# Layer 0 of a two-layer graph network re-staged, and spectral products written over their input in SBUF

## What was changed

In `phase_a`: the taps are loaded once in four pairs, 128 partitions wide, split into high and low, stored as three copies in DRAM (`taps_s`), and read back already stacked; the spectra are made four and five steps later (at `i - 6` and `i - 7` where it was `i - 2`), and stored five steps later. The tanh of the gate stays in PSUM, and `mix` reads het from PSUM. One `pow` on POOL makes both the degree's norm and the layernorm's rstd. x1 is a scalar_tensor_tensor. The order of calls in each step is new. In `phase_product`: y is written over x's slot in `x_spec`, the filters have three buffers of two slots each where they had two, and y is stored at `i - 7` where it was `i - 5`. The inputs' layout of the taps changes on the host.

```diff
 phase_a
 SP
-                    for copy in range(3):
-                        sp.dma_start(gr[copy * 2 * TAPS:(copy + 1) * 2 * TAPS, r]..., taps[:, bass.ts(i, 4 * P)])
+                    if n % TB == 0:                                   # TB = 4
+                        sp.dma_start(tr[:, :], here.rearrange("o p c -> (o p) c")).then_inc(s_tr, 16)
 ...
+                    if n % TB == 0:                                   # live(4)
+                        reached(sp, s_tl, m + 1)
+                        for copy, part in enumerate((th, tl, th)):
+                            sp.dma_start(here[:, copy]..., part[:, :].bitcast(F32)).then_inc(s_ts, 16)
+                if live(6):
+                    reached(sp, s_ts, 48 * (m + 1))
+                    sp.dma_start(gs[:, r]..., here...[:, at_step]).then_inc(s_gs[r], 16)
-                piece = n % 8 - 4
-                if 0 <= piece < PIECES and live(5 + piece):
+                piece = n % 8 - 1
+                if 0 <= piece < PIECES and live(10 + piece):
 ...
 ACT
-                    nc.scalar.activation(gh[:, :, :], gr[:, (n - 1) % RING], ACT.Copy).then_inc(s_gh, 1)
+                if live(1) and n % TB == 1:
+                    nc.scalar.activation(th[:, :], tr[:, :], ACT.Copy).then_inc(s_th, 1)
 ...
-                    nc.scalar.activation(var_eps[:, :], mv[:, v, :, 1], ACT.Identity, bias=eps[:, 0:1]).then_inc(s_ve, 1)
-                    nc.scalar.activation(gate[:, u], ps_g[:, :, :], ACT.Tanh, scale=0.5).then_inc(s_gate, 1)
+                    nc.scalar.activation(ps_g[:, :, :], ps_g[:, :, :], ACT.Tanh, scale=0.5).then_inc(s_gate, 1)
 ...
 DVE
+                    nc.vector.scalar_tensor_tensor(sums_eps[:, v, 2:4], mv[:, v, :, 1], 1.0, eps[:, :], ALU.mult, ALU.add).then_inc(s_ve, 1)
-                    nc.vector.scalar_tensor_tensor(gd[:, :, :], gate[:, v], 1.0, diff[:, :, :], ALU.add, ALU.mult).then_inc(s_gd, 1)
+                    nc.vector.scalar_tensor_tensor(gd[:, :, :], ps_g[:, :, :], 1.0, diff[:, :, :], ALU.add, ALU.mult).then_inc(s_gd, 1)
-                    nc.vector.scalar_tensor_tensor(mix[:, v], gd[:, :, :], 0.5, het[:, v],
+                    nc.vector.scalar_tensor_tensor(mix[:, v], gd[:, :, :], 0.5, ps_hh[:, 2 * v:2 * v + 2, D:2 * D],
-                        last = nc.vector.tensor_scalar(x1[:, u, b], y[:, u, b], mv[:, u, b, 0:1], rstd[:, u, b:b + 1], ...)
+                        last = nc.vector.scalar_tensor_tensor(x1[:, u, b], y[:, u, b], mv[:, u, b, 0:1],
+                                                              roots[:, u, 2 + b:3 + b].to_broadcast([P, D]), ...)
-                    nc.vector.scalar_tensor_tensor(gs[:, v], gh[:, :, :].bitcast(F32), mk[0:ROWS, 2:3], gr[:, (n - 1) % RING], ...)
+                if live(1) and n % TB == 1:
+                    nc.vector.tensor_tensor(tl[:, :], tr[:, :], th[:, :].bitcast(F32), ALU.subtract).then_inc(s_tl, 1)
 ...
 PE, the calls of one step
-  deg, hom(i-3), spectra(0), project(0), spectra(1), project(1), spectra(2), transpose(i-7), gate, spectra(3)
+  deg, project(0), spectra(i-7, 3), hom(i-3), spectra(i-6, 0), project(1), spectra(i-6, 1), transpose(i-7), gate, spectra(i-6, 2)
-                    reached(pe, s_gate, p2)                           # ahead of the gate product
+                    reached(pe, s_gd, p2)
 DVE, the calls of one step
-  deg_eps, y, diff, stats, gd, aggr, mix, x1, gs, fl
+  deg_eps, y, stats, aggr, diff, sums_eps, gd, mix, x1, fl, (tl)
 POOL, the calls of one step
-  norm, xl, al, res, rstd
+  roots (norm and rstd in one pow), xl, res, al
 phase_product
-        w = sb("w", [P, BUFS // 2, KD, CHUNKS, 2, 2, CW])
+        w = sb("w", [P, PAIRS, KD, CHUNKS, 2, 2, CW])                 # PAIRS = 3
-        y = sb("y", [P, BUFS, 2, D])
+        def place(s):
+            return x_spec[:, :, bass.ds(s, 1)].rearrange("p c o r g -> p c (o r g)")
-                    reached(sp, s_wl, i - BUFS + 2)
+                    reached(sp, s_wl, i - 2 * PAIRS + 2)
-                if live(5):
+                if live(7):
-                        reached(act, s_out[b], (turns(k, u, 3) - 1) * 16)
-                    nc.scalar.activation(y[:, b], ps[:, b, 0], ACT.Copy).then_inc(s_yc, 1)
+                    nc.scalar.activation(place(s), ps[:, b, 0], ACT.Copy).then_inc(s_yc, 1)
```

More of the change, by code:

```diff
@@ L49, in pipeline, with phase_a @@
         step(i, i % unroll, i // unroll, lambda s, i=i: 0 <= i - s < units)
-def phase_a(nc, G, x_n, x_t, adj_t, w0, b_t, masks, x1_t, taps, dft_w, w_spec):
+def phase_a(nc, G, x_n, x_t, adj_t, w0, b_t, masks, x1_t, taps, taps_s, dft_w, w_spec):
     pairs = G // 2
@@ L62, in phase_a @@
     PL = L // PIECES
+    TB = 4
+    TC = 2 * TAPS * TB * 4 * P // P
     with ExitStack() as ctx:
@@ L84, in phase_a @@
         at = sb("at", [P, RING, 2, P])
-        xn = sb("xn", [P, 2, 2, D])
+        xn = sb("xn", [P, RING, 2, D])
         xh = sb("xh", [P, 2, KD, 2 * P], F32R)
@@ L91, in phase_a @@
         fl = sb("fl", [P, 2, 2, D], F32R)
-        deg_eps = sb("deg_eps", [P, 2])
-        norm = sb("norm", [P, 2, 2])
+        sums_eps = sb("sums_eps", [P, 2, 4])
+        roots = sb("roots", [P, 2, 4])
         het = sb("het", [P, 2, 2, D])
-        gate = sb("gate", [P, 2, 2, D])
         diff = sb("diff", [P, 2, D])
@@ L103, in phase_a @@
         stats = sb("stats", [P, 2, 6])
+        eps = sb("eps", [P, 2])
         mv = sb("mv", [P, 2, 2, 2])
[L105 to L108, removed]
+        neg_half = sb("neg_half", [P, 4])
         x1 = sb("x1", [P, 2, 2, D])
@@ L114, in phase_a @@
         dw = sb("dw", [ROWS, GW], F32R)
-        gr = sb("gr", [ROWS, RING, 4, P])
-        gh = sb("gh", [ROWS, 4, P], F32R)
-        gs = sb("gs", [ROWS, 2, 4, P], F32R)
+        tr = sb("tr", [P, TC])
+        th = sb("th", [P, TC], F32R)
+        tl = sb("tl", [P, TC], F32R)
+        gs = sb("gs", [ROWS, RING, 4, P], F32R)
         spec = sb("spec", [P, 2, L, CW])
@@ L130, in phase_a @@
         s_wl = sem("weights_low")
-        s_in = [sem(f"x_adj_taps_loaded{b}") for b in range(RING)]
-        s_xn = [sem("x_nodes_loaded0"), sem("x_nodes_loaded1")]
+        s_in = [sem(f"x_adj_loaded{b}") for b in range(RING)]
+        s_xn = [sem(f"x_nodes_loaded{b}") for b in range(RING)]
         s_xh = sem("x_high")
@@ L157, in phase_a @@
         s_ve = sem("var_eps_done")
-        s_rstd = sem("rstd_done")
         s_x1 = sem("x1_done")
-        s_tr = sem("transposed")
+        s_xp = sem("transposed")
         s_x1t = sem("x1t_copied")
         s_out = [sem("x1t_stored0"), sem("x1t_stored1")]
-        s_gh = sem("taps_high")
-        s_gs = sem("taps_stacked")
+        s_tr = sem("taps_loaded")
+        s_th = sem("taps_high")
+        s_tl = sem("taps_low")
+        s_ts = sem("taps_stored")
+        s_gs = [sem(f"taps_stacked{b}") for b in range(RING)]
         s_gm = sem("spectra_made")
@@ L193, in step @@
                     sp.dma_start(at[:, r], adj_t[:, bass.ts(i, 2 * P)].rearrange("p (b m) -> p b m", b=2)).then_inc(s_in[r], 16)
-                    reached(sp, s_gs, i - RING + 1)
-                    for copy in range(3):
-                        sp.dma_start(gr[copy * 2 * TAPS:(copy + 1) * 2 * TAPS, r].rearrange("p c k -> p (c k)"),
-                                     taps[:, bass.ts(i, 4 * P)]).then_inc(s_in[r], 16)
+                    if n % TB == 0:
+                        m = k * (UNROLL // TB) + n // TB
+                        here = taps[bass.ds(m, 1)]
+                        reached(sp, s_tl, m)
+                        sp.dma_start(tr[:, :], here.rearrange("o p c -> (o p) c")).then_inc(s_tr, 16)
@@ L198, in step @@
                 if live(4):
                     p = i - 4
-                    reached(sp, s_res, p - 1)
-                    sp.dma_start(xn[:, u], x_n[:, bass.ts(p, 2 * D)].rearrange("p (b d) -> p b d", b=2)).then_inc(s_xn[u], 16)
-                piece = n % 8 - 4
-                if 0 <= piece < PIECES and live(5 + piece):
[L205 to L208, removed]
+                    reached(sp, s_res, p - RING + 1)
@@ L209, in step @@
+                if 0 <= piece < PIECES and live(10 + piece):
+                    q = i - 10 - piece
+                    half = (n - 10 - piece) % 16 // 8
+                    reached(sp, s_gw, 4 * (q + 1))
+                    sp.dma_start(w_spec[bass.ds(2 * k - 2 + half, 1), :, piece * PL:piece * PL + PL].rearrange("o p d c -> (o p) d c"),
                                  spec[:, half, piece * PL:piece * PL + PL]).then_inc(s_spec[half], 16)
@@ L213, in step @@
                     sp.dma_start(x1_t[:, :, bass.ts(p, 2 * P)], x1t[:, v]).then_inc(s_out[v], 16)
-            pipeline(sp, pairs, STAGES + 2, step, unroll=UNROLL)
+            pipeline(sp, pairs, 10 + PIECES, step, unroll=UNROLL)
             for u in range(2):
@@ L236, in f_high, with spectra_out @@
                         reached(act, s_hom, p2 - 1)
-                        reached(act, s_norm, p2 + 1)
+                        reached(act, s_root, p2 + 1)
```

(97 more changed lines are left out.)

118 lines of the change are left out of this document (55 added, 63 removed).

## The program it belongs to

```python
# layer 0, for each of 128 graphs of 128 nodes and 256 channels
norm  = (adj.sum(-1) + 1e-6) ** -0.5
f_hom = (adj @ ((x @ theta) * norm)) * norm
f_het = x @ W_h
gate  = sigmoid(x @ W_t + b_t)
x = layernorm(x + elu(gate * f_hom + (1 - gate) * f_het))
# layer 1, the part that bears on the change
h = relu(bn(conv1d(x, conv1_w, width 1)))
h = bn(conv1d(h, conv2_w, width 17, padding 8))     # along the nodes
# then relu(h + x), a similarity message pass, a GRU cell, and layernorm(x + ...)
```

## The kernel as it stood

| | us |
|---|---|
| median of three runs | 2074.39 (2072.35 to 2077.55) |
| the profiled execution, its own time | 2074.34 |
| its span | 2072.6 |
| PE busy | 1900.2 (92%) |
| DVE busy | 1508.9 (73%) |
| ACT busy | 1149.6 (55%) |
| POOL busy | 509.2 (25%) |

### Profiler output for the unedited kernel

The page is one execution under the profiler, slowest core; times in us unless marked ns, Lnnn a source line. Parts: engine busy times, 40 slices in busy tenths (PEclk is TensorE's granted clock), DMA queues, the critical chain, the costliest instruction groups (busy, mean ns, idle before and its releaser), DMA issues.

```text
span 2072.6 us, 36523 instructions
## 1 busy us (share of the span) xinstructions
PE 1900.2 (92%) x11046; PEld 1662.2 (80%) x11046; DVE 1508.9 (73%) x2960; ACT 1149.6 (55%) x2174; POOL 509.2 (25%) x438
## 2 busy tenths in 40 slices
PE   6888888888599979994999999999999999999997
PEld 5777778787499968883788888888888888888886
DVE  5999899799466666764777777777777777777774
ACT  6887788688366666663444444444444444444442
POOL 5887678587344400000000000000000000000000
PEclk9999999899799989996899999999999999999998
DMA  4655666565533277885122121212121221212110
GB/s 139 211 203 197 215 218 214 177 214 195 179 98 101 81 232 252 266 257 184 51 83 79 65 91 51 95 47 95 47 95 65 78 85 58 95 47 95 65 42 21
DMA packets 175099, 263.23 MB, mean 127 GB/s; under 512 B 13406, under 2 KB 125764, under 8 KB 170788
## 3 DMA queue, kind: packets, MB, share of 16 engines
q1 hardware_dynamic: 175012, 262.27, 37.6%
HBM read 174.14 MB, written 88.08 MB: 127 GB/s over the span
## 4 chain that ended last, share of the span: by engine, by line
PE 51%; issue 1%; DVE 1%; DMA 1%; SPq 0%; ACT 0%; POOLq 0%; POOL 0%; ACTq 0%; DVEq 0%
PE c_ps_g L1440 38%; PE c_ps_m L1418 4%; PE c_ps_m L1449 2%; PE c_ps_y L1475 1%; PE c_ps_m L1451 1%; PE c_ps_y L1533 1%; PE c_ps_m L1533 1%; PE c_ps_m L1450 1%; DMA c_yf<-y_spec 1%; PE c_ps_s L1518 0%; PE c_ps_y L1534 0%; PE c_ps_m L1534 0%; PE c_ps_s L1489 0%; PE c_ps_g L1492 0%; DVE c_wi_l L1383 0%
## 5 line engine op out<-in xcount | busy, mean ns | idle before, releaser
L1209 POOL TENSOR_TENSOR c_rstd<-c_var_eps,c_neg_half 128x4 f32<-128x4 f32 x32 | 32.2, 1007 | 1078.3 <-DVE c_var_eps L1347 1078.3
L1132 ACT ACTIVATE c_yo<-c_ps_y,c_shift,c_rstd 128x256 f32<-128x256 f32 x128 | 61.8, 563 | 169.5 <-DVE c_shift L1355 169.5
L1440 PE MATMUL c_ps_g<-c_ch,c_wi_l 128*128 128x512 f32 x384 | 154.4, 402 | 0.0
L1440 PE MATMUL c_ps_g<-c_nh,c_wi_l 128*128 128x512 f32 x384 | 153.2, 399 | 0.0
L1440 PE MATMUL c_ps_g<-c_xh,c_wh_l 128*128 128x512 f32 x384 | 152.2, 396 | 0.0
L1440 PE MATMUL c_ps_g<-c_xl,c_wh_h 128*128 128x512 f32 x384 | 152.1, 396 | 0.0
L1440 PE MATMUL c_ps_g<-c_xh,c_wh_h 128*128 128x512 f32 x384 | 151.6, 395 | 0.0
L1440 PE MATMUL c_ps_g<-c_ch,c_wi_h 128*128 128x512 f32 x384 | 151.6, 395 | 0.0
L1440 PE MATMUL c_ps_g<-c_cl,c_wi_h 128*128 128x512 f32 x384 | 151.5, 394 | 0.0
L839 PE MATMUL m_ps<-m_wh,m_xl 128*128 128x256 f32 (+1 forms) x406 | 132.6, 327 | 20.3 <-DVE m_wl L819 20.2
L1440 PE MATMUL c_ps_g<-c_nl,c_wi_h 128*128 128x512 f32 x384 | 151.1, 394 | 0.0
(11 more groups left out here) (225 smaller groups left out, 6426.3 us busy)
## 6 DMA issues: line engine op xcount, KB each, us to landing
w_spec<-a_spec SPq DMA_DIRECT2D x32, 1088.0 KB, 11.1
m_w<-w_spec SPq DMA_DIRECT2D x34, 1024.0 KB, 7.7
a_xt<-in_x_t SPq DMA_DIRECT2D x64, 256.0 KB
a_xn<-in_x_n SPq DMA_DIRECT2D x64, 256.0 KB, 9.4
x_t<-a_x1t SPq DMA_DIRECT2D x64, 256.0 KB, 9.7
s_x<-x_t SPq DMA_DIRECT2D x64, 256.0 KB, 3.0
y_spec<-m_y SPq DMA_DIRECT2D x64, 256.0 KB, 5.6
c_x<-x_t SPq DMA_DIRECT2D x32, 512.0 KB, 4.2
```

The costliest lines, as they stand in the source:

```text
L1132: nc.scalar.activation(yo[:, b], ps_y[:, b], ACT.Identity, bias=shift[:, b:b + 1], scale=rstd[:, b:b + 1]).then_inc(s_yo, 1)
L1440: last = nc.tensor.matmul(out, stationary, moving, start=(count == 0), stop=(count == total - 1))
```

## Timing with the edit

The kernel now needs 2.2% less time.

The changed kernel takes 2029.66 us (2027.25 to 2030.98), against 2074.13 us before: 44.5 us less, a ratio of 0.9782 (95% interval 0.9765 to 0.9799). The span of the profiled execution fell from 2072.6 to 2029.1 us, by 43.5 us.

What follows compares the result with a forecast made beforehand. It took PE and DVE, waiting on each other, to bound the first stage, with PE the limit after the change. Its terms summed as 2074 - 44 + 12 - 6 = 2036 us, range 2012 to 2062 us.

Steps and rivals of the forecast that it cites:

- its largest term: Layer 0's steps, the first stage: 44 us saved, as DVE gets less work and PE's wait for `fl` mostly goes.
- PE and DVE wait on each other; the change takes work from DVE, and PE becomes the limit: First stage: PE busy 418.70 and DVE 425.92 of 480 us, neither full; with less DVE work PE limits.
- PE becomes the limit at 6.5 us a pair: First stage: PE's busy 418.70 us over 64 gives 6.5 us a pair, with DVE down to about 5.6.
- 1.0 us a pair less on DVE, and that is what pays: First stage: DVE's work falls 1.0 us a pair net, from about 6.7 to 5.6 us.
- x1's new form brings 0.6 us a pair, its two operations going from 776 to 472 ns: DVE in the first stage: x1's two operations become scalar_tensor_tensor, 472 ns instead of 776, 0.6 us less a pair.
- The 42.3 us of PE's wait for `fl` mostly go because the projection stands in between: First stage: hom's 42.3 us wait for DVE's last operation should mostly go, with the first projection placed between them.
- 44 us saved in the steps: First stage: a counted saving of 44 us from less DVE work and PE's shorter waits.
- 12 us lost in the drain: Drain: last spectra five steps later and filter stores behind them cost 12 us, an estimate.
- 6 us saved in the slot products: Product stage: 6 us saved of PE's 20.2 us wait for `wl`; a first 10.5 us wait stays despite the third buffer.
- The forecast rival: First stage: late `gd` and taps through DRAM in one queue keep a pair's time; 2082 us with longer drain; slower 0.07.

## Review

### Why the sum held and the reason behind its largest term did not

The main cause of the 44.5 us is that the change takes the taps' three loads of 34 rows a pair out of the queue of transfers, which had set layer 0's pace. Three edits of the kernel before that left those loads in place (PE's first projection ahead of hom, `gd` and `mix` with operands in PSUM, and both) all kept its time, 2073.5 to 2077.9 us against 2074.1, and a stretch from the first to the last gate product of 499 to 500 us. With both edits in and the three loads made one of 102 rows, the same bytes, the kernel took 2053.5 us and the stretch 480.0 us. SP, which issues the transfers, then stood waiting for the engines for 115 of 250 us. With the three loads it had been 17 us, and in the changed kernel it is 100.

Only 20 of the 47.5 us that the stretch lost are shown to be the loads' own. The other parts count once the queue is free: undone in the changed kernel, the first projection's place costs 12 us and the PSUM operands 24 us. The last 27 us, from 480.0 to the changed kernel's 452.7, were not taken apart. They hold the rest of the change: the taps split once in four pairs, the new places of the spectra, the one pow, x1's form, the rest of the new order, and four buffers for x_n where there were two. Two waits point at where to look: PE waited 46.7 us for the copy of spectra in the kernel with one load and 17.5 us in the changed one, and SP's wait for a free buffer of x_n, 102.2 of 250 us, has no counterpart in the changed kernel.

Point by point:

- "PE and DVE wait on each other; the change takes work from DVE, and PE becomes the limit": this step failed for the kernel before. There DVE's busy time was cut from 427 to 358 of 480 us with PSUM operands and the first projection ahead of hom, and nothing was gained. PE is indeed nearly full afterwards, 426 of 447 us.
- "PE becomes the limit at 6.5 us a pair": this is too low, as the busy time of a 480 us window was divided by 64 pairs, and the window holds 60.5 steps of 7.94 us. PE's busy time is 6.9 us a step in both kernels (435.24 and 431.90 us over 63 steps), and the step fell from 7.94 to 7.19 us.
- "1.0 us a pair less on DVE, and that is what pays": measured were 0.9 us, 7.1 to 6.1 us a step of busy time (445.58 and 387.05 us over 63 steps), but that is not what pays. With an operation of 754 ns a pair added on DVE the changed kernel took 2032.6 us, 3 us more.
- "x1's new form brings 0.6 us a pair, its two operations going from 776 to 472 ns": this term was misread. 776 ns is the mean of operations of 400 ns and of others slowed to as much as 1385 ns; the new form takes 470 ns at its shortest, so by itself it is 70 ns longer. With the old form and only the first projection moved the mean was 436 ns, and in the changed kernel it is 660. What counts is the POOL operation beside it. The 0.2 us a pair that x1 did fall by, and the PSUM operands, which the prediction gave no value and which brought 227 and 409 ns, are why DVE's sum came out near all the same: that is luck.
- "The 42.3 us of PE's wait for `fl` mostly go because the projection stands in between": they went, but with the projection back behind hom in the changed kernel they stayed away; 12 us were lost to a wait for the spectra's copy.
- "44 us saved in the steps": 47.5 us measured. The 44 were counted and not worked out, and rest on a cause that pays nothing by itself, so their nearness is luck. PE's idle time bounds what such a change can win, whatever held PE up: it was 65.0 us in the stretch before, of which 20.8 us are left.
- "12 us lost in the drain": 17.6 us. The drain itself took 8 us more (last gate product to PE's last operation, 15.5 and 23.5 us). There PE's granted clock was down at 0.68 where it had been 0.88, between its levels of 1.2 and 2.4 GHz, after spectra with waits between them (8.4 us in 13 waits). The gap behind it took 9.6 us more (11.6 and 21.2 us), in which the last four stores of filters, 4.4 MB, ran with hardly any other work beside them.
- "6 us saved in the slot products": 13.6 us, the term that was most off. PE's waits for filters fell by 8.3 us (20.2 to 11.9), and the 1218 recorded matmuls took 5.1 us less busy time (197.32 and 192.25 us), with the clock at 0.99 where it was 0.98. The third buffer carries it: with two buffers in the changed kernel the stage took 224.5 us, with three and the old time of the stores 194.0 us against 193.5. The y over x's slot was in both; it was not tried alone.
- The forecast rival, a slower kernel because the gate product waits for `gd`, did not come: that wait is 2 us in all.

Errors of -3.5, +5.6 and -7.6 us in the three terms make the time 6 us lower than the 2036 predicted.

### What to carry to other kernels

When an engine seems to be the limit at 89% and has gaps, look at the issuing queue too. Three signs together point to a queue that paces the kernel, even though nearly every engine's wait names another engine: issue instructions that follow each other without a pause, issues that take longer than their shortest, and transfers of the same size that land late at a moderate mean DMA share. The test is to change the transfers and nothing else: here three loads of 34 rows became one of 102. A change with several remedies is understood only from both ends: each of two of them brought nothing on the kernel before, and cost 12 and 24 us when taken from the whole. And a mean duration is not the price of an operation's form: look at its shortest and its median first, and at what runs beside the long ones.

### What the runs showed of the hardware that was not expected

Three loads of 34 rows of 2 KB weigh far more than their 204 KB. With three a pair, a load of x took 1108 ns to issue (median) and at its shortest 560 ns; the taps' loads took 241 ns at their shortest and up to 3635 ns; a store of x1 landed after 10.0 us. With one load of 102 rows, a load of x took 731 ns to issue and a store of x1 landed after 3.9 us. Three issues at their shortest are 0.7 us of a step of 7.9, so it is hardly their number; the number of loads and their rows were not varied apart.

The Trainium skill, page "DMA: Bandwidth & Descriptors", section "Why a DMA increments its semaphore by 16 and not by 1", states that a transfer issued from SP is split over the largest number of engines up to 16 that divides the outermost dimension of both its sides. By that rule 34 rows run on 2 engines and 102 rows on 6. The late landings at a mean share of 0.59 fit that; no run here shows a single DMA engine's load.

A DVE operation with two tensors in SBUF is slowed by POOL's work, and can slow it: `gd` took 1658 ns with its operands in SBUF and 683 ns with one in PSUM, beside the same POOL operation `res`, and POOL's `al` took 1156 and 746 ns. The page "GPSIMD Engine Reference" of the Trainium skill, section "Key points", names this contention for VectorE's instructions with two SBUF inputs or in a 2-port perf mode. For two inputs the trace agrees, and shows that it can more than double an operation. x1's old form reads only one tensor from SBUF, and its two operations of a pair took 1.70 us beside `res` and 0.72 us away from it; whether it ran in such a mode no run shows.
